# Another order for a front part that is threaded through window attention: two coupling cycles, then the recurrence, then the third cycle

**Trace summary.** How to read it: one execution, slowest core, us unless ns; L and a number is a source line. 1 busy time by engine, 2 the same in 40 slices (tenths; PEclk the granted TensorE clock), 3 DMA queues, 4 the chain that set the end, 5 groups by cost and what they waited for, 6 DMA issues and landing times.

```text
span 3390.5 us, 42783 instructions
## 1 busy us (share of the span) xinstructions
PE 2495.8 (74%) x15888; PEld 1405.7 (41%) x15888; DVE 2032.8 (60%) x3331; ACT 1720.8 (51%) x2879; POOL 885.9 (26%) x452
## 2 busy tenths in 40 slices
PE   4676787776876777866778677786786867868776
PEld 2343343443534434444345343443444434444433
DVE  5457484664837658375583846738457384673564
ACT  4447364463644636356463554635645355553543
POOL 0024050231502315023240323303233032420432
PEclk8788898888988889888899788897888978889898
DMA  1000000000010000100101001010000100001010
GB/s 56 25 10 15 22 21 16 27 15 25 18 32 13 12 26 18 32 13 12 29 15 33 16 9 32 12 32 16 21 20 12 34 15 21 23 9 32 18 38 11
DMA packets 47157, 72.59 MB, mean 21 GB/s; under 512 B 6224, under 2 KB 22992, under 8 KB 46672
## 3 DMA queue, kind: packets, MB, share of 16 engines
q1 hardware_dynamic: 46928, 69.57, 7.9%
HBM read 33.90 MB, written 4.19 MB: 11 GB/s over the span
## 4 chain that ended last, share of the span: by engine, by line
PE 41%; DVE 26%; issue 15%; ACT 14%; POOL 2%; SPq 0%; DMA 0%; DVEq 0%; POOLq 0%; ACTq 0%
PE ps L526 6%; PE ps L669 4%; PE ps L385 4%; ACT big L725 4%; PE ps L642 3%; PE ps L610 3%; ACT L725 3%; PE ps L538 3%; PE ps L600 2%; PE ps L675 2%; DVE work L1266 2%; DVE big L1270 2%; PE ps L565 2%; DVE den L1290 2%; PE ps L566 2%
## 5 line engine op out<-in xcount | busy, mean ns | idle before, releaser
L725 ACT ACTIVATE big<-ps 128x512 f32<-128x512 f32 x896 | 492.0, 596 | 515.1 <-PE ps L600 212.6
L1393 POOL TENSOR_TENSOR work<-work,big 128x1024 f32<-128x1024 f32 x128 | 313.5, 2449 | 1515.2 <-DVE big L1270 1515.2
L1389 POOL TENSOR_TENSOR work<-work,rden 128x1024 f32<-128x1024 f32 x128 | 244.9, 1913 | 819.3 <-DVE rden L1292 819.3
L1290 DVE TENSOR_REDUCE den<-work 128x8 f32<-128x1024 f32 x128 | 155.6, 1216 | 292.7 <-ACT work L725 291.9
L600 PE MATMUL ps<-const,work 128*128 128x128 f32 x1024 | 169.3, 314 | 134.2 <-POOL work L1389 117.5
L1397 POOL TENSOR_TENSOR work<-work,rn 128x1024 f32<-128x1024 f32 x128 | 264.0, 2062 | 10.0
L1275 DVE TENSOR_REDUCE ssq<-big 128x16 f32<-128x1024 f32 x128 | 154.0, 1203 | 165.8 <-ACT big L725 165.8
L610 PE MATMUL ps<-big,v_shift 128*64 128x64 f32 x2048 | 181.4, 253 | 69.7 <-ACT big L725 69.7
L610 PEld LDWEIGHTS ps<-big,v_shift 128*64 128x64 f32 x2048 | 164.7, 166 | 136.3 <-issue 136.3
L385 PE MATMUL ps<-z_c,front_w 128*128 128x512 f32 x256 | 157.0, 723 | 80.5 <-DVE z_c L1178 42.4
L600 PEld LDWEIGHTS ps<-const,work 128*128 128x128 f32 x1024 | 135.8, 161 | 191.3 <-POOL work L1389 127.6
(11 more groups left out here) (215 smaller groups left out, 5310.8 us busy)
## 6 DMA issues: line engine op xcount, KB each, us to landing
v_shift<-v_win SPq DMA_DIRECT2D x240, 128.0 KB, 2.2
mlp_w<-in_mlps SPq DMA_DIRECT2D x16, 533.0 KB, 4.9
layer_w<-in_layers SPq DMA_DIRECT2D x32, 256.0 KB, 3.4
layer_w<-in_layers SPq DMA_DIRECT2D x16, 512.0 KB, 5.0
x_in<-in_x SPq DMA_DIRECT2D x8, 512.0 KB, 4.7
out<-work SPq DMA_DIRECT2D x8, 512.0 KB, 3.7
big<-in_table SPq DMA_DIRECT2D x1, 2048.0 KB, 9.9
front_w<-in_front SPq DMA_DIRECT2D x1, 1408.0 KB, 5.7
```

The lines of the kernel that those rows point to most:

```text
L725: return nc.scalar.activation(out, in_, func, **more)
L1290: nc.vector.tensor_reduce(den[:, i % 2, :], by_row(p_win[:, i % 2, :]), axis=AX, op=ALU.add).then_inc(p_sum.sem, 1)
L1389: add(p, p, each(rden[:, i % 2, :], P), ALU.mult).then_inc(p_norm.sem, 1)
L1393: add(rot[:, i % 2, :], rot[:, i % 2, :], rot_sin, ALU.add).then_inc(rot_sum.sem, 1)
```

**Timings so far.**

| quantity | value |
|---|---|
| median of three runs | 3392.9 us (3392.42 to 3395.39) |
| the profiled execution's own time, and its span | 3392.35 us, 3390.5 us |
| PE busy | 2495.8 us, 74% |
| DVE busy | 2032.8 us, 60% |
| ACT busy | 1720.8 us, 51% |
| POOL busy | 885.9 us, 26% |
| chain that ended last | PE 41%, DVE 26%, issue 15%, ACT 14% |
| mean granted clock of PE | 0.866 |

**Computes.**

```python
xn = layernorm(x)
# branch A: one RWKV block
h = ln(xn, ln1_w, ln1_b); z = h + (h - shift(h)) * ts
k, v, r = z @ Wk.T, z @ Wv.T, sigmoid(z @ Wr.T)
# per channel over the 1024 steps, a log-space recurrence:
#   out_t = (exp(b-p)*a + exp(u+k-p)*v) / (exp(b-p) + exp(u+k-p)),  p = max(b, u+k)
#   a, b  = exp(b-p2)*a + exp(k-p2)*v,  p2 + log(exp(b-p2) + exp(k-p2)),  p2 = max(b, k)
x1 = xn + r * wkv(u, k, v)
h2 = ln(x1, ln2_w, ln2_b); z2 = mix(h2, roll(h2))
s = x1 + sigmoid(z2 @ Wcr.T) * (relu(z2 @ Wck.T) ** 2 @ Wcv.T)
# branch B: three coupling cycles on the same xn
gf = global_net(xn.mean(tokens))             # 128 -> 64 -> 32 -> 1, gelu, gelu, sigmoid
out = xn
for _ in range(3):
    tf = coupling_net(out)                   # 128 -> 128 -> 64 -> 32 -> 1, gelu x3, sigmoid
    out = out + (0.1 + ar * (0.7 * gf + 0.3 * tf - 0.5) * 2) * twist(out)
x = x + s * silu(out)
# then attention over all tokens with cos/sin features of q and k, and beside it
# two layers: windowed attention (8 heads of 64, window 64) and a gated GELU MLP
```

**Change tried.** The coupling network becomes a generator of its own on PE, ACT and DVE and is called twice, for cycles 0 and 1 and, after the recurrence, for cycle 2. Cycles 0, 1 and 2 now begin at places 17, 27 and 51; the recurrence is at 37 to 50 and what follows the cycles is 6 places later (61 and 84 instead of 55 and 78). The three small global-net products move ahead of the first cycle and to PSUM bank 7. Since the cycles overwrite `xn`, ACT first copies it to `xn1`, to which the recurrence's last step adds. In the window layers the Exp of the weights asks for the table set that holds Ln and Exp.

```diff
-        CYCLE_0, SECOND, OUT0 = 25, 25 + 10 * CYCLES, 48 + 10 * CYCLES
+        WKV0 = 37
+        CYCLE_AT, SECOND, OUT0 = (17, 27, WKV0 + 14), WKV0 + 24, WKV0 + 47
...
# TensorE
-                for c in range(2):
-                    yield from place.until(11 + c)
...
+                yield from place.until(12)
+                pe.wait_ge(xn_c.sem, xn_c.at(b, 2))
+                pe.wait_ge(mean_done.sem, mean_done.at(b, 1))
+                mm(ps[0:64, 7, 0:1], w("gc1"), mean_c[:, :], start=True, stop=True).then_inc(gc_ps.sem, 1)
...
+                def network(cycles):
+                    for cy in cycles:
+                        at = CYCLE_AT[cy]
+                        for c in range(2):
+                            yield from place.until(at + c)
+                            if cy == 2:
+                                pe.wait_ge(wkv[c].sem, wkv[c].at(b, 15))
+                            elif cy:
+                                pe.wait_ge(cycle[c].sem, cycle[c].at(b, 3 * cy))
...
+                yield from network((0, 1))
+                for c in range(2):
+                    yield from place.until(WKV0 + c)
+                    pe.wait_ge(cycle[c].sem, cycle[c].at(b, 6))
                     product(w("wk"), z_c, c).then_inc(k_ps.sem, 1)
...
+                yield from network((2,))
...
# ScalarE
+                for c in range(2):
+                    yield from place.until(11 + c)
+                    act.wait_ge(xn_c.sem, xn_c.at(b, c + 1))
+                    fn(xn1[:, cols(c)], xn[:, cols(c)], ACT.Copy).then_inc(xn1_c.sem, 1)
...
                 def exps(i):
+                    tables(ACT.Ln)
                     act.wait_ge(s_sub.sem, s_sub.at(li, i + 1))
                     fn(p_win[:, i % 2, :], p_win[:, i % 2, :], ACT.Exp).then_inc(p_sb.sem, 1)
...
# VectorE: the scans and the steps between them move with the recurrence, e.g.
                 for c in range(2):
-                    yield from place.until(16 + c)
+                    yield from place.until(WKV0 + 5 + c)
                     step = wkv[c]
...
-                    stt(xn1[:, cols(c)], e_a[:, cols(c)], 0.5, xn[:, cols(c)], ALU.mult, ALU.add).then_inc(step.sem, 1)
+                    stt(xn1[:, cols(c)], e_a[:, cols(c)], 0.5, xn1[:, cols(c)], ALU.mult, ALU.add).then_inc(step.sem, 1)
```

More of the change, by code:

```diff
@@ L241, in build @@
         hpad0 = sig("hpad0")
+        xn1_c = sig("xn1_c", 2)
         mix_a, mixed = sig("mix_a", 2), sig("mixed", 2)
@@ L394, in block0 @@
                     turn4(c, lambda i: xn_tt[:, i, :]).then_inc(xn_ps.sem, 1)
+                yield from place.until(12)
+                pe.wait_ge(xn_c.sem, xn_c.at(b, 2))
+                pe.wait_ge(mean_done.sem, mean_done.at(b, 1))
+                mm(ps[0:64, 7, 0:1], w("gc1"), mean_c[:, :], start=True, stop=True).then_inc(gc_ps.sem, 1)
+                yield from place.until(14)
+                pe.wait_ge(gc_sb.sem, gc_sb.at(b, 1))
+                mm(ps[:, 7, 1:2], w("gc2", 64), g1[0:64, :], start=True, stop=True).then_inc(gc_ps.sem, 1)
@@ new lines, in block0 @@
+                yield from place.until(16)
+                pe.wait_ge(gc_sb.sem, gc_sb.at(b, 2))
+                mm(ps[:, 7, 2:3], w("gc3", 32), g2[0:32, :], start=True, stop=True).then_inc(gc_ps.sem, 1)
+                def network(cycles):
[7 more added lines that the diff above has]
+                                pe.wait_ge(cycle[c].sem, cycle[c].at(b, 3 * cy))
+                            else:
+                                pe.wait_ge(xn_c.sem, xn_c.at(b, c + 1))
+                                pe.wait_ge(mixed.sem, mixed.at(b, c + 1))
+                                if c:
+                                    pe.wait_ge(gc_sb.sem, gc_sb.at(b, 3))
+                            product(w("cn1"), xn, c).then_inc(cn_ps.sem, 1)
+                        for c in range(2):
+                            yield from place.until(at + 2 + c)
+                            pe.wait_ge(cn_sb.sem, cn_sb.at(b, 8 * cy + c + 1))
+                            for q in range(2):
+                                lo = c * HALF + q * 256
+                                last = mm(ps[q * 64:(q + 1) * 64, 6 + c, 0:256], w("cn2"), k_c[:, lo:lo + 256], start=True, stop=True)
+                            last.then_inc(cn_ps.sem, 1)
+                        for c in range(2):
+                            yield from place.until(at + 4 + c)
+                            pe.wait_ge(cn_sb.sem, cn_sb.at(b, 8 * cy + 2 + c + 1))
+                            for h in range(2):
+                                at_p = c * 64 + h * 32
+                                last = mm(ps[at_p:at_p + 32, 6 + c, 256:HALF], cn3_low[:, :] if h else w("cn3")[:, 0:32],
+                                          v_c[:, c * 256:(c + 1) * 256], start=True, stop=True)
+                            last.then_inc(cn_ps.sem, 1)
+                        for c in range(2):
+                            yield from place.until(at + 6 + c)
+                            pe.wait_ge(cn_sb.sem, cn_sb.at(b, 8 * cy + 4 + c + 1))
+                            rows = slice(c * 64, (c + 1) * 64)
+                            for h in range(2):
+                                last = mm(ps[:, 6 + c, h * 256:(h + 1) * 256], cn4_half[rows, h, :], aa[rows, 0:256], start=True, stop=True)
+                            last.then_inc(cn_ps.sem, 1)
+                        for c in range(2):
+                            yield from place.until(at + 8 + c)
+                            pe.wait_ge(cn_sb.sem, cn_sb.at(b, 8 * cy + 6 + c + 1))
+                            product(twist, xn, c).then_inc(cn_ps.sem, 1)
@@ L395, in block0 @@
+                yield from network((0, 1))
                 for c in range(2):
-                    yield from place.until(11 + c)
-                    pe.wait_ge(xn_c.sem, xn_c.at(b, c + 1))
-                    pe.wait_ge(mixed.sem, mixed.at(b, c + 1))
+                    yield from place.until(WKV0 + c)
+                    pe.wait_ge(cycle[c].sem, cycle[c].at(b, 6))
                     product(w("wk"), z_c, c).then_inc(k_ps.sem, 1)
                 for c in range(2):
-                    yield from place.until(13 + c)
+                    yield from place.until(WKV0 + 2 + c)
@@ L404, in block0 @@
                 for c in range(2):
-                    yield from place.until(15 + c)
+                    yield from place.until(WKV0 + 4 + c)
                     pe.wait_ge(v_sb.sem, v_sb.at(b, c + 1))
                     product(w("wr"), z_c, c).then_inc(r_ps.sem, 1)
[L409 to L421, removed]
-                    for c in range(2):
[L423 to L455, removed]
@@ L755, in block0 @@
                 for c in range(2):
-                    yield from place.until(12 + c)
+                    yield from place.until(11 + c)
+                    act.wait_ge(xn_c.sem, xn_c.at(b, c + 1))
+                    fn(xn1[:, cols(c)], xn[:, cols(c)], ACT.Copy).then_inc(xn1_c.sem, 1)
+                yield from place.until(13)
+                act.wait_ge(gc_ps.sem, gc_ps.at(b, 1))
+                fn(g1[0:64, :], ps[0:64, 7, 0:1], ACT.Gelu, bias=v("gc_b1", 64), scale=1.0 / T).then_inc(gc_sb.sem, 1)
@@ new lines, in block0, with network @@
+                yield from place.until(15)
+                act.wait_ge(gc_ps.sem, gc_ps.at(b, 2))
+                fn(g2[0:32, :], ps[0:32, 7, 1:2], ACT.Gelu, bias=v("gc_b2", 32)).then_inc(gc_sb.sem, 1)
+                yield from place.until(17)
+                act.wait_ge(gc_ps.sem, gc_ps.at(b, 3))
+                fn(tg[:, :], ps[:, 7, 2:3], ACT.Tanh, bias=dv("half_gc_b3"), scale=0.5).then_inc(gc_sb.sem, 1)
+                def network(cycles):
+                    for cy in cycles:
+                        at = CYCLE_AT[cy]
+                        for c in range(2):
+                            yield from place.until(at + 1 + c)
+                            act.wait_ge(cn_ps.sem, cn_ps.at(b, 10 * cy + c + 1))
+                            fn(k_c[:, cols(c)], ps[:, 6 + c, :], ACT.Gelu, bias=v("cn_b1")).then_inc(cn_sb.sem, 1)
+                        for c in range(2):
+                            yield from place.until(at + 3 + c)
+                            act.wait_ge(cn_ps.sem, cn_ps.at(b, 10 * cy + 2 + c + 1))
+                            fn(v_c[:, c * 256:(c + 1) * 256], ps[:, 6 + c, 0:256], ACT.Gelu, bias=vec_twice[:, VEC["cn_b2"]:VEC["cn_b2"] + 1]).then_inc(cn_sb.sem, 1)
+                        for c in range(2):
+                            yield from place.until(at + 5 + c)
+                            act.wait_ge(cn_ps.sem, cn_ps.at(b, 10 * cy + 4 + c + 1))
+                            rows = slice(c * 64, (c + 1) * 64)
+                            fn(aa[rows, 0:256], ps[rows, 6 + c, 256:HALF], ACT.Gelu, bias=vec_four[rows, VEC["cn_b3"]:VEC["cn_b3"] + 1]).then_inc(cn_sb.sem, 1)
+                        for c in range(2):
+                            yield from place.until(at + 7 + c)
```

(76 more changed lines are left out.)

**Outcome.** New time over old: 0.9392, so faster.

The changed kernel takes 3186.36 us (median of 4 runs, 3183.2 to 3190.27) against 3392.66 us (4 runs, 3391.96 to 3395.39): a ratio of 0.9392 with a 95% interval of 0.9377 to 0.9407. That is 206 us less, more than twice the 93 us that were forecast, and outside the range.

A forecast was written before the change was run, and what follows sets the result against it. Whichever of DVE or ACT the front work loads bounds each slot; DVE sets the two long ones. Gains 25.5 less costs 11 give 14.5 us a pass, about 100 over seven, kept at 93: 3300 us, range 3245 to 3360.

The forecast's parts named there:

- The two long slots: Neighbouring middle-pass slots holding the recurrence, 17.0 and 22.8 us: fall to about 12.5 us each, giving back 4.5 and 10 us.
- The stretch ahead of the first Exp: Middle pass, ahead of the two long slots: rid of the first scans, it gives about 6 us.
- The cycles' slots: Cycles' later slots: about 5 us gained, as weights' Exp shares the norms' table set and one 1.283 us load a slot goes.
- The first layer's end: Costs 6 us: recurrence steps stand in order before the last evictions and between the moments and the normalising.
- The second layer: Costs 3 us on first slots, taking the third cycle's end, and some 2 us net on its end, where Sin alternates.
- Table loads: Loads per pass fall only from 33 to 31, against 247 in all before.

**Why the prediction was right about the direction and wrong about the size.**

The prediction was faster by 93 us, to 3300 us, with a range down to 3245 us; the measured time is 3186.36 us, 206 us less than before. The main cause of the outcome is twofold, and both parts were measured. From the first product of z (the recurrence's mixed input) on, the front part moves six places later in the host's queues. This alone, in the old order, brought the kernel to 3266.67 us (126 us). Then comes the order, with two coupling cycles in the slots and the recurrence in the last of them, in the drain (a layer's two last slots, where little of the host's work is left) and in the MLP part. It brings the kernel to 3199.02 us (68 us more). The table request for the weights' Exp adds the last 13 us, which is little above the noise. The shares were measured in this sequence; the new order at the old places was not run.

Term by term, for one middle pass (a slot reaches from the weights' Exp of one tile of 128 tokens to that of the next):

- **The two long slots, 14.5 us forecast, 14.4 us measured.** Right: 16.9 and 22.9 us became 12.7 and 12.7, of which the table request gave 2.6 us (without it they took 14.4 and 13.6 us). VectorE was what made them long: with its recurrence steps replaced by memsets in the old order they took 14.1 and 13.1 us. What I had not seen is why VectorE was so busy. Its SBUF-only steps waited for whole GpSimd operations; one of 32 columns still took 2.34 us. The recurrence's 240 steps on VectorE took 258 us in the whole run before and 205 us after.
- **The stretch ahead of the first Exp, 6 us forecast, 11.9 us measured.** Mis-sized. I counted only the scans that leave VectorE. But TensorE waited 4.79 us for z at the old place and held the host's projection of the second tile behind it. With the recurrence's VectorE steps replaced by memsets and that wait kept (4.93 us), the stretch was 45.2 us. With everything from the first product of z on six places later, where the scans leave the stretch too, it was 39.9 us, near the 39.6 us after the change. So about 6 us of it were the scans, and 5 to 6 us the wait together with the products of z, their copies and the Exps that stood in the stretch.
- **The cycles' slots, 5 us forecast, about 1 us measured.** Wrong. The slot behind the first Exp fell by 1.9 us, and the four from the fourth Exp on rose from 56.8 to 57.7 us. Without the table request they took 12.7 and 59.1 us, so the request gave 2.0 us there, where I had put 5. The rest was given back to the work that now stands there: with the recurrence's VectorE steps replaced by memsets in the changed kernel the four slots took 55.4 us, 2.3 us less.
- **The first layer's end, 6 us of cost forecast, 0.1 us measured.** Wrong. VectorE is busy 7.5 us longer in it for the same length (55.3 after 55.2 us); it had 32 us of idle time there. The recurrence isn't free in that place: with its VectorE steps replaced by memsets in the new order the end takes 51.7 us, so it costs 3.6 us. Other front work moved out of the end and may pay for that, but this was not isolated.
- **The second layer, 5 us of cost forecast, 3.2 us of gain measured.** Wrong in sign. The six places pushed the Sin steps and their table loads into the last MLP part, which grew from 28.2 to 31.9 us, while the second layer's slots and drain fell from 140.3 to 133.4 us. The old order six places later shows the same (168.5 to 164.9 us), so this is the later place and not the order.
- **Table loads.** The total fell from 247 to 232, as counted (33 to 31 a pass). Without the request the new layout has 267. In the old order the request took 14 loads away and the time stayed (ratio 0.9983, 0.9962 to 1.0003), so 1.283 us a load is not a price by itself.

Against the forecast of 14.5 us this pass gave 30.4 us. The misses are 8.2 us on the second layer, 5.9 us on the stretch and 5.9 us on the first layer's end, less 4 us on the cycles' slots.

The step that failed as a whole is that I took the change for an exchange between slots and the layer's end, and shaded the sum down for long chains. The new constants also moved everything behind the cycles by six places, and the first use of z too, and I gave that no term of its own. It turned out the larger one, 126 us of the 206 where it comes first. What the later places give to each stage was read from one trace. Which single step brings the 3.6 us by which they shorten the second layer was not isolated.

**What to carry to other kernels.**

When one piece of work is threaded through another, look first at where each engine's queue meets a value that has only just been asked for: a front step that waits there holds every host step behind it. Here, moving it and all that follows six places later made the last MLP part 2.8 us longer and the pass about 17 us shorter. Put work on VectorE whose operands all lie in SBUF where GpSimd is idle, for its steps can take as long as GpSimd's; one of 32 columns took 2.34 us. And to learn what a piece of work costs where it stands, replace it by memsets that raise the same semaphores, in both layouts: the same steps cost 154 us in one place and 55 us in the other. What is left between the layouts then is not theirs.

**What the runs showed of the hardware.**

- VectorE steps with SBUF operands alone stretched to the end of a GpSimd operation that ran: 2.34 us for 32 columns, 0.18 us otherwise. This held for two-input steps, for tensor_scalar with one input (1.89 us) and for the scans (two of 32 columns 2.60 us; two of 512 columns 4.44 us, and 2.53 us where GpSimd stood idle). Steps that read PSUM, and reductions, kept their time (1.22 us each in those slots), and a one-column memset stayed at 0.06 us.
- TensorE's granted clock was 0.65, 0.78 and 0.79 in the three slots before and 1.00 in all three after, 0.72, 0.84 and 0.72 in the old order six places later. These are mixtures of its levels of 1.2 and 2.4 GHz: two products of 512 columns took 2.05 us after TensorE had waited 4.79 us for z, at a granted clock of 0.50 (1.2 GHz), and 1.12 us directly behind the turn in the old order six places later, at 1.00 (2.4 GHz). How much of the gain is this clock was not separated; TensorE's busy time fell by 48 us in all.
- In the Trainium skill, "ScalarE: Activation LUTs", section "Table sets: the hidden batching unit", one set serves both Ln and Exp. The trace agrees, for with the request no load stands between a weights' Exp and the Ln of the norms in its slot. A load took 1.283 us in every run.
